# Experts' stage: the next group's transposes and router product one block of expert products later

**Profiler page.** How to read it: one execution, slowest core, us unless ns; L and a number is a source line. 1 busy time by engine, 2 the same in 40 slices (tenths; PEclk the granted TensorE clock), 3 DMA queues, 4 the chain that set the end, 5 groups by cost and what they waited for, 6 DMA issues and landing times. The chain is left out here.

```text
span 3569.0 us, 129826 instructions
## 1 busy us (share of the span) xinstructions
PE 3238.3 (91%) x51114; PEld 2769.3 (78%) x51114; DVE 2515.5 (70%) x6738; ACT 1817.0 (51%) x4493; POOL 1239.5 (35%) x1122
## 2 busy tenths in 40 slices
PE   6999989989999988898999999999995999999999
PEld 5777777878787777787777778877774877777777
DVE  5676767676767766676767667666674787878787
ACT  4566656555556655565656656566562222222221
POOL 3333333334334433333333334434321222222222
PEclk9999999999999999999999999999997999999999
DMA  4222222222222222222222222222221111111110
GB/s 136 73 74 71 72 74 71 71 74 68 74 68 77 85 72 69 74 69 71 76 69 74 74 68 74 68 77 84 67 71 66 43 42 42 43 37 48 37 48 24
DMA packets 158631, 238.73 MB, mean 67 GB/s; under 512 B 30232, under 2 KB 82504, under 8 KB 157768
## 3 DMA queue, kind: packets, MB, share of 16 engines
q1 hardware_dynamic: 158024, 230.33, 20.1%
HBM read 194.58 MB, written 35.67 MB: 65 GB/s over the span
## 5 line engine op out<-in xcount | busy, mean ns | idle before, releaser
L442 POOL TENSOR_TENSOR oT_lo<-oT,oT_hi 128x512 fp32r<-128x512 f32 x256 | 331.2, 1294 | 1486.3 <-ACT oT_hi L526 1460.9
L543 ACT ACTIVATE kd_sb<-bank_scores,decay 128x64 f32<-128x64 f32 x2048 | 447.0, 329 | 644.4 <-PE bank_scores L741 641.4
L896 DVE SCALAR_TENSOR_TENSOR s_mid<-s_mid,lam_bc,bank_nums 128x65 f32<-128x65 f32 x1280 | 361.4, 282 | 46.9 <-DVE s_mid L896 1.4
L450 POOL TENSOR_TENSOR qs_sb<-lam_bc,qk_sb 128x512 f32<-128x512 f32 x256 | 336.0, 1312 | 156.3 <-PE bank_nums L725 118.6
L741 PE MATMUL bank_scores<-qk_sb 64*64 64x128 f32 x8192 | 343.1, 272 | 30.7 <-issue 30.6
L896 DVE SCALAR_TENSOR_TENSOR s_mid<-carry,lam_bc,bank_nums 128x65 f32<-128x65 f32 x256 | 72.3, 282 | 422.7 <-PE bank_dense L732 421.2
L508 ACT ACTIVATE qk_sb<-bank 128x512 f32<-128x512 f32 x512 | 318.4, 622 | 35.3 <-PE bank L582 17.8
L915 DVE TENSOR_TENSOR_SCAN decay<-a_bc,eye 128x512 f32<-128x512 f32 x256 | 316.6, 1237 | 23.6 <-DMA a_bc<-rows_dram 23.6
L510 ACT ACTIVATE qk_sb<-qk_sb 128x512 f32<-128x512 f32 x512 | 324.2, 633 | 16.3
L525 ACT ACTIVATE oT<-bank 128x512 f32<-128x512 f32 x256 | 153.0, 598 | 304.1 <-PE bank L707 303.3
L1268 DVE SCALAR_TENSOR_TENSOR acc<-bank,comb,acc 128x256 f32<-128x256 f32 x512 | 229.7, 475 | 100.9 <-ACT acc L1136 91.3
(11 more groups left out here) (217 smaller groups left out, 9604.4 us busy)
## 6 DMA issues: line engine op xcount, KB each, us to landing
a_bc<-rows_dram SPq DMA_DIRECT2D x512, 128.0 KB, 2.9
lam_bc<-rows_dram SPq DMA_DIRECT2D x512, 128.0 KB, 2.9
x_in<-in_L_attn_x_dram SPq DMA_DIRECT2D x32, 512.0 KB, 6.3
x_res<-in_L_attn_x_dram SPq DMA_DIRECT2D x32, 512.0 KB, 3.9
x_dram<-x_res SPq DMA_DIRECT2D x32, 512.0 KB, 3.4
x<-x_dram SPq DMA_DIRECT2D x32, 512.0 KB, 3.3
out_dram<-x SPq DMA_DIRECT2D x32, 512.0 KB, 2.9
ew_raw<-in_L_ffn_expert_W_dram SPq DMA_DIRECT2D x8, 256.0 KB, 5.8
```

Source lines behind the costliest of these rows:

```text
L442: pool.tensor_tensor(oT_lo[:, u, :], oT32[:, :], oT_hi[:, u, :].bitcast(F32), ALU.subtract).then_inc(oT_lo_ready, 1)
L450: pool.tensor_tensor(qs_sb[:, na, :], lam_bc[na][:, :], q_sb, ALU.mult).then_inc(qs_ready, 1)
L543: ins = act.activation(kd_sb[:, t, hd * DH:(hd + 1) * DH], KTR[:, hd, t * CK:(t + 1) * CK], ACT.Copy, scale=decay[:, hd, t, CK - 1:CK])
L896: dve.scalar_tensor_tensor(dst, src, lam_bc[nb][:, (ch + 1) * CK - 1:(ch + 1) * CK], U[ch], ALU.mult, ALU.add).then_inc(state_step, 1)
```

**Old kernel.**

| what | value |
|---|---|
| time, median of 3 (lowest to highest) | 3577.42 us (3575.98 to 3580.57) |
| the profiled execution: its time, its span | 3570.81 us, 3569.0 us |
| TensorE busy, whole span | 3238.3 us (91%) |
| VectorE busy | 2515.5 us (70%) |
| ScalarE busy | 1817.0 us (51%) |
| GpSimd busy | 1239.5 us (35%) |
| 2840 to 3520 us, within the experts' stage: TensorE, VectorE busy of 680 us | 660.92 us, 545.00 us |
| mean granted TensorE clock (share of full speed) | 0.99 |

**Task.**

```python
h = _layernorm(x, axis=-1) * (1 + cb) + sb
# _L0_ffn_ref(h, gate_W, gate_b, expert_W, expert_b):
scores = jnp.maximum((x @ gate_W + gate_b) / TEMP, EPS)
p = jax.nn.softmax(scores, axis=-1)
_, topk_idx = jax.lax.top_k(p, K)
topk_mask = jax.nn.one_hot(topk_idx, E, dtype=p.dtype).sum(-2) > 0
w = jnp.maximum(p, W_THRES)
w_gather = jnp.take_along_axis(w, topk_idx, axis=-1)
w = w / w_gather.sum(-1, keepdims=True)
comb = jnp.where(topk_mask, w, jnp.zeros_like(w))
y = jnp.einsum('bsd,edf->bsef', x, expert_W) + expert_b
out = jnp.einsum('bsef,bse->bsf', y, comb) / K
# then
x = x + gb * out
```

**Patch.** The two sets of transposes of group T + 1 are issued after blocks 1 and 2 of group T, where they came after blocks 0 and 1; the router's product after block 3, where it came after block 2. On VectorE the subtraction of the low part stands behind the additions of three blocks, where it stood behind those of two.

```diff
                         biases(T)
-                    if j < KT and exists(T + 1):
-                        transpose_h(T + 1, j)
-                    if j == KT and exists(T + 1):
+                    if 1 <= j <= KT and exists(T + 1):
+                        transpose_h(T + 1, j - 1)
+                    if j == KT + 1 and exists(T + 1):
                         gate(T + 1)
...
-                adds(0, 2 * BLOCK_ADDS)
+                adds(0, ROUTE_BLOCK * BLOCK_ADDS)
                 if exists(T + 1):
                     h_low(T + 1, (s + 1) % 2)
-                adds(2 * BLOCK_ADDS, ROUTE_BLOCK * BLOCK_ADDS)
```

**Effect.** New time over old: 1.006, so slower.

The changed kernel takes 3598.84 us (median of 6 runs, 3592.87 to 3603.64) against 3576.89 us (6 runs, 3573.07 to 3580.57): a ratio of 1.006, 95% interval 1.0047 to 1.0072. It is slower by about 22 us. The profiled executions stand at spans of 3599.0 and 3569.0 us.

What follows compares the result with a forecast made beforehand. The prediction took VectorE's routing, without slack behind the router's scores, to bound each experts' group: 1.6 - 0.46 = 1.1 us later, counted as 1.0 over about 30 groups, 30 us more, giving 3607 us, range 3592 to 3620.

Steps and rivals of the forecast that it cites:

- The transposes' wait for the normalised tokens goes: TensorE, experts' stage: the change removes the transposes' wait on VectorE, 0.6 us a group (14.9 us over 25 waits).
- The scores come 2.3 us later: Router's product on TensorE: one block later costs 2.94 us, less the 0.6 us wait, so scores arrive about 2.3 us later.
- Routing starts 1.6 us later: VectorE: free earlier with the low part moved, it waits for the scores, so routing starts about 1.6 us later.
- The chain gets back 0.46 us: VectorE's routing: it regains 0.46 us, the wait for block 3's product; nothing else in the routing shrinks.
- There is no slack at the group's end: Group's end: the final transposition starts right behind routing, so nothing absorbs 1.6 - 0.46 = 1.1 us.
- TensorE will stand still about 1.7 us a group: TensorE: waits for additions freeing block 5's banks and for routing weights, about 1.7 us a group instead of 0.6.
- The way to a gain, at 3559 us: Rival, VectorE's routing: ending as early as now, only 0.6 us a group counts, saving 18 us; faster given 0.06.

**Why the prediction was right, and which of its terms were off.**

The main cause of the 22 us: the router's product comes later, VectorE's routing chain starts behind it, and that chain ends just when TensorE would transpose its result, so almost nothing absorbs the delay. A group is the time until VectorE takes up the scores, plus the chain behind them, plus what passes from the finished weights to their transposition. The medians over 31 groups of each trace, counted from the start of the transposition of the routing weights:

| kernel | scores taken up after, us | chain to the weights, us | weights to transposition, us | group, us |
|---|---|---|---|---|
| before | 12.37 | 13.01 | 0.12 | 25.52 |
| changed | 13.76 | 12.46 | 0.06 | 26.28 |
| before, router's product alone later | 14.58 | 12.46 | 0.06 | 27.10 |
| changed, low part back behind two blocks of additions | 14.11 | 12.45 | 0.06 | 26.62 |
| changed, block 3's additions ahead of the statistics | 13.72 | 12.57 | 0.15 | 26.44 |
| changed, statistics moved into VectorE's wait | 13.86 | 11.78 | 0.06 | 25.70 |

The three columns add up to the group within 0.02 us in each row. Where TensorE waits for the weights, it starts 0.05 to 0.06 us behind them, and in the changed kernel it does so in each of the 31 groups. In the two rows with 0.12 and 0.15 us, most groups were ended by TensorE's own last product, with the weights ready a little earlier.

Moving the router's product alone by one block made a group 1.58 us longer and the kernel 52 us slower (3621.47 against 3569.16 us); the later transposes and the later low part together then give back 0.82 us a group. What is left, 26.28 - 25.52 = 0.76 us over about 30 groups, is 23 us, as the times say.

In the group of the kernel before whose rows the forecast read, TensorE's biases, and the transposes that waited for the normalised tokens, were these (start us, duration us, instruction, idle before it):

```profile
3184.46 0.64 PE L1219 MATMUL bank_nums<-eb,combT 72*128 72x256 f32 x4
3185.79 0.65 PE L1189 MATMUL bank_dense<-ident,xn 128*128 128x128 f32 x4 [0.69 <-ACT xn L1124]
```

The steps of the forecast, one by one:

- *The transposes' wait for the normalised tokens goes, and it hung on VectorE.* Right: before it was 14.9 us in 25 waits, after the view of waits has none of that kind. In the kernel before, VectorE finished the variance right behind routing at 3207.32, GpSimd worked on it from 3207.40 to 3208.94, and ScalarE normalised from 3209.06. The wait was undersized. Biases and transposes started 1.33 us apart in the rows above; in a group without the wait it was 0.48 us (3159.75 and 3160.23). A listed wait of 0.69 us thus cost 0.85 us, since the modelled end of a matmul reaches into the idle time behind it. For the mean listed wait of 0.60 us that makes, by estimate, about 0.76 us.
- *The scores come 2.3 us later.* This term was off. The router's product moved from 10.99 us after the group's start to 12.97 (medians), by 1.98 us. The 2.94 us taken for a block held the short gaps around the transposes and the router's product as well, where an undisturbed block of the changed kernel takes 2.77 us (3093.16 to 3095.93); and the 0.6 us taken off for the wait should have been about 0.76.
- *Routing starts 1.6 us later, because VectorE is free sooner and waits for the scores.* The mechanism was right: VectorE now idles 1.13 us until the scores come. Measured are 13.76 - 12.37 = 1.39 us.
- *The chain gets back 0.46 us, its wait for block 3's product, and nothing more.* Measured 13.01 - 12.46 = 0.55 us.
- *There is no slack at the group's end.* Right but for 0.12 - 0.06 = 0.06 us. So 1.39 - 0.55 - 0.06 = 0.78 us arrived, by the medians of the groups 0.76, where the forecast had put 1.0 to 1.1. At 30 groups that is the difference between 30 us and 22 us. The two misses, in the start and in the chain, point the same way and did not cancel; the forecast of 3607 us was 8 us high, within its range.
- *TensorE will stand still about 1.7 us a group, for block 5's banks and for the weights.* The places were right; the listed idle time is 0.54 + 0.29 = 0.83 us. From start to start it is more: block 5's first product followed the product ahead of it by 0.90 us (3105.73 to 3106.63) and the transposition of the weights by 0.66 us (3115.07 to 3115.73), where the usual distance is 0.23, so 0.67 + 0.43 = 1.10 us. The group's own balance gives more again: it grew by 0.76 us while a wait of about 0.76 us went, so the new places cost about 1.5 us. Part of the rest is that the second product behind a wait also comes late, 0.34 us after the first (3106.63 to 3106.97).
- *The way to a gain, at 3559 us, asked that routing end as early in the group as before.* It did not, since the scores' delay was over twice what the chain got back.

Whether block 5's wait for its banks set the time was tried as well: with block 3's additions put ahead of the statistics that wait went, block 6 waited 1.46 us instead, and the kernel took 3601.15 us. The wait moved and the group stayed as long, so this run by itself does not tell the waits for banks from the chain. The weights do: in the changed kernel TensorE waits for them at the end of every group. And shortening the chain was what helped: with the four statistics moved into VectorE's idle time the kernel took 3578.53 us, 1.002 times the kernel before, where the changed kernel took 1.006 times.

**What to carry to other kernels.**

When an engine is 97% busy and its few waits lead back to one other engine, that other engine's chain can be what sets the loop, as it does here: add up the time until the chain's input arrives and the chain itself, and see whether the pair equals the period. Moving the producer later to remove a small wait pays only if the chain behind it has slack at its end; here it had 0.06 us, and a wait of about 0.76 us was traded for about 1.5 us. Price waits and blocks from start to start, since listed idle times behind pipelined matmuls are too short.

**What the runs showed of the hardware.**

Two routing steps are far slower than the others, and it is their moment that makes them so. Below, the changed kernel: timeline of VectorE, then of GpSimd.

```profile
3107.90 0.17 DVE L1323 TENSOR_REDUCE red<-first 128x4 f32<-128x32 f32 x1
...
3108.38 0.76 DVE L1324 TENSOR_TENSOR first<-first,red 128x32 f32<-128x32 f32 x1
...
3109.46 1.05 DVE L1326 SCALAR_TENSOR_TENSOR tmp<-first,prob 128x32 f32<-128x32 f32 x1
```

```profile
3107.80 1.30 POOL L1096 TENSOR_TENSOR acc<-acc,gb 128x512 f32<-128x512 f32 x1 [13.24 <-DVE acc L1268]
3109.17 1.29 POOL L1098 TENSOR_TENSOR x<-x,acc 128x512 f32<-128x512 f32 x1
```

Both steps end 0.04 to 0.05 us behind a GpSimd operation (3109.14 behind 3109.10, 3110.51 behind 3110.46), while a reduction that ran beside the first took its usual 0.17 us. With block 3's additions put ahead of the statistics GpSimd started earlier, 2.92 us after the scores were taken up and not 4.59, and the slow steps were L1321 and L1322:

```profile
3109.77 0.54 DVE L1321 TENSOR_TENSOR first<-prob,red 128x32 f32<-128x32 f32 x1
...
3110.57 1.11 DVE L1322 TENSOR_TENSOR first<-first,rank 128x32 f32<-128x32 f32 x1
```

while L1324 took 0.17 us. There GpSimd's operations ended at 3110.26 and 3111.63, and the two steps at 3110.31 and 3111.68. The Trainium skill, page "SBUF — State Buffer", section "SBUF: two separate sides", says that a VectorE operation with two SBUF inputs and a GpSimd operation that reads SBUF take turns on a shared port pair, and that whoever comes second waits for the whole instruction of the first. The trace agrees: all four slow steps have two inputs in SBUF and end with the GpSimd operation, and the reduction has one. In the changed kernel both slow steps lie on the chain that sets the group: they take 0.76 + 1.05 us where two steps at 0.17 us would take 0.34, so by estimate they hold about 1.5 of the chain's 12.46 us, about twice what the change cost. No run moved GpSimd's operations out of their way.

The group with the loop's jump differs between traces. In the changed kernel TensorE stood idle for 3.58 us at the jump, and its granted clock was 0.53 from 3172.90 to 3178.50 us:

```profile
3172.97 0.79 PE L1180 MATMUL bank<-ew_hi,h_hi 128*128 128x512 f32 x1 [3.58 <-issue]
...
3173.56 0.63 PE L1181 MATMUL bank<-ew_lo,h_hi 128*128 128x512 f32 x1
...
3173.98 0.63 PE L1182 MATMUL bank<-ew_hi,h_lo 128*128 128x512 f32 x1
```

Starts lie 0.42 us apart there, against 0.23 in the other groups: the lower of the clock's two levels, 1.2 GHz. From the first product behind the jump to the biases it took 5.25 us (3172.97 to 3178.22), in the kernel before 2.86 us (3156.89 to 3159.75). So the clock accounts for about 2.4 us of the 4.3 us by which this group is longer, and none of that is part of the 0.76 us a group.

The six traces do not sort by the length of the idle time. The clock fell behind 3.58 us of it in the changed kernel, and behind 3.58 us (router's product alone later), 3.21 us (low part put back) and 3.20 us (statistics moved) in three others; in these last three it was 0.69 over a stretch of 5.5 us. It stayed at 1.00 behind 3.24 us (the kernel before) and 3.18 us (additions put ahead of the statistics). Each kernel has one trace, so what decides it stays open.
